# Two graph layers: the mixer's matmuls ahead of the scatter's, and layer 1's one-hot matrices read from memory

### Which function is being tuned?

```python
h = jnp.einsum('nf,fhd->nhd', x, W)
a_src = jnp.sum(h * att_src, axis=-1)
a_dst = jnp.sum(h * att_dst, axis=-1)
e = jax.nn.leaky_relu(a_src[src] + a_dst[dst], NEG_SLOPE)
e_max = jax.ops.segment_max(e, dst, num_segments=N)
e_exp = jnp.exp(e - e_max[dst])
denom = jax.ops.segment_sum(e_exp, dst, num_segments=N)
alpha = e_exp / (denom[dst] + 1e-16)
msg = h[src] * alpha[:, :, None]
out = jax.ops.segment_sum(msg, dst, num_segments=N)
```

### Which lines change?

In TensorE's step the mixer's matmuls come before all four scatter windows; before, three windows came ahead of the mixer and one behind it. Layer 0 still builds its one-hot matrices and transposes, and SyncE stores both to memory (256 KB and 128 KB a group). Layer 1 builds none: SyncE reads both back, into rings of 5 and 4 slots. The ring of transposes grows from 2 to 4 slots in both layers, and layer 1 has 4 banks for the scatter's sums where it had 3. Semaphores of earlier stages are cleared and freed ahead of each edge loop.

```diff
--- before.py
+++ after.py
@@ -70,6 +70,12 @@
         sem = self.nc.alloc_semaphore(name=self.name(name))
         self.semaphores.append(sem)
         return sem
+
+
+def retire_semaphores(nc, count):
+
+    nc.clear_and_free_semaphores(list(Memory.semaphores[:count]))
+    del Memory.semaphores[:count]
 
 
 def clear_semaphores(nc):
@@ -678,9 +684,10 @@
 
 
 
-    def __init__(self, nc, m, c, heads, ring, rows, win, scores, acc, self_loops):
+    def __init__(self, nc, m, c, heads, ring, rows, win, scores, acc, self_loops, hot_rows, hot_t_rows):
         self.nc, self.c, self.heads, self.ring, self.rows, self.win = nc, c, heads, ring, rows, win
         self.scores, self.acc, self.self_loops = scores, acc, self_loops
+        self.hot_rows, self.hot_t_rows, self.fetch = hot_rows, hot_t_rows, self_loops
         self.two = 2 * heads
         self.most, self.most_t, self.diag = m.sb("most", [P, heads]), m.sb("most_t", [heads, 1]), m.sb("diag", [heads, heads])
         self.z = m.sb("z", [P, NT, heads])
@@ -690,12 +697,16 @@
             self.own = m.sb("own", [P, NT, heads])
         self.got = m.sb("got", [128, ring, GW, D + self.two])
         self.hot = m.sb("hot", [128, 5, GW, 128])
-        self.off = m.sb("off", [128, GW, 128])
-        self.hot_t = m.sb("hot_t", [128, 2, GW, 128], BF16)
+        self.hot_t = m.sb("hot_t", [128, 4, GW, 128], BF16)
+        if not self.fetch:
+            self.off = m.sb("off", [128, GW, 128])
+            self.ps_t = m.ps("ps_t", [128, GW, 128])
+        self.hot_moved, self.hot_t_moved = [m.sem(f"hot_moved{r}") for r in range(5)], [m.sem(f"hot_t_moved{r}") for r in range(4)]
         self.dst_sum, self.both_ready = m.sb("dst_sum", [128, 2, GW, self.two]), m.sem("both_ready")
         self.both, self.logit = m.sb("both", [128, GW, self.two]), m.sb("logit", [128, 2, GW, heads])
-        self.ps_t, self.ps_d = m.ps("ps_t", [128, GW, 128]), m.ps("ps_d", [128, 512])
-        self.ps_m = m.ps("ps_m", [128, 3, 512])
+        self.ps_d = m.ps("ps_d", [128, 512])
+        self.sums = GW if self.fetch else 3
+        self.ps_m = m.ps("ps_m", [128, self.sums, 512])
         (self.bound_step, self.reduced, self.turned, self.diagonal, self.spread, self.table, self.own_logit,
          self.own_weight) = (m.sem(n) for n in "bound_step reduced turned diagonal spread table own_logit own_weight".split())
         self.acc_ready = m.sem("acc_ready")
@@ -723,6 +734,28 @@
                                     in_offset=bass.IndirectOffsetOnAxis(ap=src[:, j:j + 1], axis=0)
                                     ).then_inc(self.gathered[r], 16)
 
+    def save_hot(self, sp, g):
+        sp.wait_ge(self.hot_ready, 2 * g + 2)
+        sp.dma_start(self.hot_rows[g], self.hot[:, g % 5, :, :].rearrange("p w n -> p (w n)")).then_inc(self.hot_moved[g % 5], 16)
+        sp.wait_ge(self.hot_t_ready, g + 1)
+        sp.dma_start(self.hot_t_rows[g], self.hot_t[:, g % 4, :, :].rearrange("p w n -> p (w n)")
+                     ).then_inc(self.hot_t_moved[g % 4], 16)
+
+    def fetch_hot(self, sp, g):
+        if g >= 4:
+            sp.wait_ge(self.dst_ready, g - 3)
+        sp.dma_start(self.hot_t[:, g % 4, :, :].rearrange("p w n -> p (w n)"), self.hot_t_rows[g]
+                     ).then_inc(self.hot_t_moved[g % 4], 16)
+        if g >= 5:
+            sp.wait_ge(self.scattered, (g - 4) * GW)
+        sp.dma_start(self.hot[:, g % 5, :, :].rearrange("p w n -> p (w n)"), self.hot_rows[g]).then_inc(self.hot_moved[g % 5], 16)
+
+    def end_moves(self, sp):
+        for r in range(5):
+            sp.wait_ge(self.hot_moved[r], 16 * len(range(r, NG, 5)))
+        for r in range(4):
+            sp.wait_ge(self.hot_t_moved[r], 16 * len(range(r, NG, 4)))
+
     def turn_most(self, pe, ps_turned, ps_spread):
         c, H = self.c, self.heads
         pe.wait_ge(self.reduced, 1)
@@ -738,29 +771,36 @@
 
     def spread_dst(self, pe, g):
         numbers = self.buckets(mybir.EngineType.PE, g)
-        pe.wait_ge(self.hot_t_ready, g + 1)
+        if self.fetch:
+            pe.wait_ge(self.hot_t_moved[g % 4], 16 * (g // 4 + 1))
+        else:
+            pe.wait_ge(self.hot_t_ready, g + 1)
         if g == 0:
             pe.wait_ge(self.table, 1)
         else:
             pe.wait_ge(self.summed, g)
         for j in range(GW):
-            last = pe.matmul(self.ps_d[:, 3 * self.two * j:3 * self.two * (j + 1)], self.hot_t[0:P, g % 2, j, :],
+            last = pe.matmul(self.ps_d[:, 3 * self.two * j:3 * self.two * (j + 1)], self.hot_t[0:P, g % 4, j, :],
                              self.parts[0:P, bass.ds(numbers[j], 1), :], start=True, stop=True)
         last.then_inc(self.dst_ready, 1)
 
     def scatter(self, pe, g, windows):
         pe.wait_ge(self.weighed, g + 1)
+        if self.fetch:
+            pe.wait_ge(self.hot_moved[g % 5], 16 * (g // 5 + 1))
         wide = D + self.heads
         for j in windows:
             n = g * GW + j
-            if n >= 3:
-                pe.wait_ge(self.added, n - 2)
-            pe.matmul(self.ps_m[:, n % 3, 0:wide], self.hot[:, g % 5, j, :], self.got[:, g % self.ring, j, 0:wide],
+            if n >= self.sums:
+                pe.wait_ge(self.added, n - self.sums + 1)
+            pe.matmul(self.ps_m[:, n % self.sums, 0:wide], self.hot[:, g % 5, j, :], self.got[:, g % self.ring, j, 0:wide],
                       start=True, stop=True).then_inc(self.scattered, 1)
 
     def take_hot_t(self, act, g):
         act.wait_ge(self.hot_turned, g + 1)
-        act.copy(self.hot_t[:, g % 2, :, :], self.ps_t[:]).then_inc(self.hot_t_ready, 1)
+        if g >= 4:
+            act.wait_ge(self.hot_t_moved[g % 4], 16 * (g // 4))
+        act.copy(self.hot_t[:, g % 4, :, :], self.ps_t[:]).then_inc(self.hot_t_ready, 1)
 
     def raise_logits(self, act, g):
         act.wait_ge(self.logit_ready, g + 1)
@@ -817,6 +857,7 @@
         less, ones = self.column("less", g), self.c["ones"]
         if g >= 5:
             act.wait_ge(self.scattered, (g - 4) * GW)
+            act.wait_ge(self.hot_moved[g % 5], 16 * (g // 5))
         if g >= 1:
             act.wait_ge(self.hot_ready, 2 * g)
         for j in range(GW):
@@ -860,7 +901,7 @@
         elif self.self_loops:
             dve.wait_ge(self.acc_ready, self.heads + 2)
         dve.wait_ge(self.scattered, n + 1)
-        dve.tensor_tensor(at, at, self.ps_m[0:P, n % 3:n % 3 + 1, 0:D + self.heads], ALU.add).then_inc(self.added, 1)
+        dve.tensor_tensor(at, at, self.ps_m[0:P, n % self.sums:n % self.sums + 1, 0:D + self.heads], ALU.add).then_inc(self.added, 1)
 
 
 def edges_beside_mix(nc, edges, mix):
@@ -872,7 +913,17 @@
 
         @block.sync
         def _(sp):
-            mix.start_loads(sp)
+            if edges.fetch:
+                for g in range(4):
+                    edges.fetch_hot(sp, g)
+                mix.start_loads(sp)
+                for g in range(4, NG):
+                    edges.fetch_hot(sp, g)
+            else:
+                mix.start_loads(sp)
+                for g in range(NG):
+                    edges.save_hot(sp, g)
+            edges.end_moves(sp)
 
         @block.gpsimd
         def _(pool):
@@ -885,36 +936,40 @@
 
         @block.tensor
         def _(pe):
-            edges.turn_hot(pe, 0)
+            make = not edges.fetch
+            if make:
+                edges.turn_hot(pe, 0)
             edges.turn_most(pe, mix.banks[:, 2, :], mix.banks[:, 1, :])
             edges.spread_dst(pe, 0)
-            edges.turn_hot(pe, 1)
+            if make:
+                edges.turn_hot(pe, 1)
             edges.spread_dst(pe, 1)
-            edges.turn_hot(pe, 2)
+            if make:
+                edges.turn_hot(pe, 2)
             for g in range(NG):
                 if g + 2 < NG:
                     edges.spread_dst(pe, g + 2)
-                edges.scatter(pe, g, range(3))
-                if g + 3 < NG:
+                if make and g + 3 < NG:
                     edges.turn_hot(pe, g + 3)
                 mix.on_tensor(pe, g)
-                edges.scatter(pe, g, [3])
+                edges.scatter(pe, g, range(GW))
 
         @block.scalar
         def _(act):
-            for g in range(4):
-                edges.mark(act, g)
-            edges.take_hot_t(act, 0)
+            make = not edges.fetch
+            if make:
+                for g in range(4):
+                    edges.mark(act, g)
+                for g in range(3):
+                    edges.take_hot_t(act, g)
             edges.raise_own(act)
-            edges.take_hot_t(act, 1)
-            edges.take_hot_t(act, 2)
             edges.raise_logits(act, 0)
             for g in range(NG):
                 if g + 1 < NG:
                     edges.raise_logits(act, g + 1)
-                if g + 4 < NG:
+                if make and g + 4 < NG:
                     edges.mark(act, g + 4)
-                if g + 3 < NG:
+                if make and g + 3 < NG:
                     edges.take_hot_t(act, g + 3)
```

(6 more changed lines are left out.)

### Where does the old version spend its time?

How to read it: one execution, slowest core, us unless ns; L and a number is a source line. 1 busy time by engine, 2 the same in 40 slices (tenths; PEclk the granted TensorE clock), 3 DMA queues, 4 the chain that set the end, 5 groups by cost and what they waited for, 6 DMA issues and landing times. The chain is left out here.

```text
span 2774.4 us, 35554 instructions
## 1 busy us (share of the span) xinstructions
PE 1887.8 (68%) x8587; PEld 1395.7 (50%) x8588; DVE 1369.5 (49%) x3948; ACT 979.0 (35%) x2494; POOL 1280.6 (46%) x1406
## 2 busy tenths in 40 slices
PE   0696776776744399999950596778878887045980
PEld 0464555555534366676640354556656665044660
DVE  4446776777682323333323345546555566534221
ACT  0434755655613011111101233445555464131220
POOL 0326777777761011111127523657667576212435
PEclk9997989999975599999985798789989899555555
DMA  2003333333413511111122113333233233134333
GB/s 81 27 27 99 104 98 102 104 98 101 108 46 110 194 33 32 34 34 31 33 66 60 40 46 90 87 82 95 78 82 95 73 101 89 48 77 132 92 82 93
DMA packets 120935, 215.34 MB, mean 78 GB/s; under 512 B 27471, under 2 KB 85191, under 8 KB 120558
## 3 DMA queue, kind: packets, MB, share of 16 engines
q0 software_dynamic: 55248, 139.51, 19.1%
q1 hardware_dynamic: 65566, 74.44, 8.5%
HBM read 179.21 MB, written 34.58 MB: 77 GB/s over the span
## 5 line engine op out<-in xcount | busy, mean ns | idle before, releaser
L722 POOL DMA_INDIRECT b_got<-source_rows,win_src x832 | 868.6, 1044 | 400.2 <-issue 227.7
L758 PE MATMUL b_ps_m<-b_got,b_hot 128*128 128x264 f32 (+1 forms) x1664 | 523.2, 444 | 270.2 <-DVE b_got L853 270.2
L758 PEld LDWEIGHTS b_ps_m<-b_got,b_hot 128*128 128x128 f32 x1664 | 324.5, 213 | 335.2 <-DVE b_got L853 289.9
L863 DVE TENSOR_TENSOR l_acc<-l_acc,b_ps_m 125x264 f32 (+1 forms) x832 | 352.2, 423 | 143.4 <-PE b_ps_m L758 132.6
L823 ACT ACTIVATE b_off<-count,win_less 128x128 f32<-128x128 f32 x832 | 264.0, 389 | 78.0 <-PE b_ps_m L758 74.8
L853 DVE TENSOR_TENSOR b_got<-b_got 128x1024 f32<-128x1024 f32 x208 | 253.4, 1218 | 1.2 <-ACT b_got L767 1.2
L763 ACT CAST b_hot_t<-b_ps_t 128x512 bf16<-128x512 f32 x208 | 121.8, 586 | 299.4 <-PE b_ps_t L736 299.2
L1898 POOL COPY x_idx<-f_token 128x1 int32 (+1 forms) x115 | 21.1, 184 | 420.3 <-PE x_ps_x L1956 320.9
L1964 PE MATMUL x_ps_h<-f_w,x_xt 128*128 x448 | 203.9, 598 | 0.6 <-ACT x_xt L2011 0.6
L1982 PE MATMUL x_ps_y<-f_w,x_ht 128*128 x896 | 202.8, 379 | 1.1 <-DVE x_ht L2035 1.1
L1982 PEld LDWEIGHTS x_ps_y<-f_w,x_ht 128*128 128x128 f32 x896 | 165.9, 190 | 21.5 <-issue 1.3
(11 more groups left out here) (298 smaller groups left out, 3136.1 us busy)
## 6 DMA issues: line engine op xcount, KB each, us to landing
f_w<-in_L_ffn_W SPq DMA_DIRECT2D x16, 1024.0 KB, 12.5
results<-x_y SPq DMA_DIRECT2D x112, 128.0 KB, 1.7
b_got<-source_rows,win_src POOLq DMA_INDIRECT x832, 2.8
f_b<-in_L_ffn_b SPq DMA_DIRECT2D x1, 4096.0 KB, 21.3
normed_rows<-g_xs SPq DMA_DIRECT2D x10, 375.0 KB
source_rows<-p_row SPq DMA_DIRECT2D x25, 132.8 KB
source_rows<-p_row SPq DMA_DIRECT2D x25, 128.9 KB
x<-in_x SPq DMA_DIRECT2D x1, 3125.0 KB
```

The lines of the kernel that those rows point to most:

```text
L722: pool.indirect_dma_start(out=self.got[:, r, j, :], out_offset=None, in_=self.rows, in_offset=bass.IndirectOffsetOnAxis(ap=src[:, j:j + 1] ...
L758: pe.matmul(self.ps_m[:, n % 3, 0:wide], self.hot[:, g % 5, j, :], self.got[:, g % self.ring, j, 0:wide], start=True, stop=True).then_inc( ...
L863: dve.tensor_tensor(at, at, self.ps_m[0:P, n % 3:n % 3 + 1, 0:D + self.heads], ALU.add).then_inc(self.added, 1)
```

### What were the times without the change?

| what | value |
|---|---|
| median of 3 runs | 2771.71 us |
| the profiled execution's own time | 2776.15 us |
| its span in the profile | 2774.4 us |
| first to last scatter weight load | 235.7 to 2360.2 us |
| TensorE matmul, busy over the span | 1887.8 us, 68% |
| VectorE | 1369.5 us, 49% |
| GpSimd | 1280.6 us, 46% |
| ScalarE | 979.0 us, 35% |
| gathers of both layers (832) | 868.6 us busy, 1044 ns each |
| TensorE / GpSimd busy in 450 to 600 us (layer 0) | 102.36 / 118.09 us of 150 |
| TensorE / GpSimd busy in 1950 to 2100 us (layer 1) | 121.86 / 96.70 us of 150 |

### What was expected?

GpSimd's gathers were taken to bound layer 0 and TensorE's loop layer 1, until layer 1 meets the gathers' pace. Sum: 2771.7 - 75 + 4 = 2701 us, range 2665 to 2765 us.

### Faster or slower?

New time over old: 0.9733, so faster.

| | before | after |
|---|---|---|
| median of 4 runs each | 2771.86 us | 2695.03 us |
| lowest to highest | 2763.4 to 2777.97 us | 2693.47 to 2697.36 us |
| span of the profiled execution | 2774.4 us | 2692.8 us |
| scatter, first to last weight load, layer 0 | 235.7 to 806.0, 570.3 us | 237.0 to 805.2, 568.2 us |
| the same, layer 1 | 1724.6 to 2360.2, 635.6 us | 1721.4 to 2279.2, 557.8 us |

The ratio is 0.9733, 95% interval 0.9711 to 0.9755. The spans differ by 81.6 us, of which 77.8 us are layer 1's edge loop and 2.1 us layer 0's.

What follows compares the result with a forecast made beforehand.

Steps and rivals of the forecast that it cites:

- Layer 1 falls to the gathers' own pace, layer 0 gains nothing; 75 us: Layer 1's edge loop speeds up to layer 0's gather rate, 75 us taken from 73 to 102; layer 0 hardly waits for TensorE.
- TensorE's loop limits layer 1, and 0.70 us of transposes plus the filled wait free it: Layer 1's step: four transposes fewer (0.70 us) and mixer matmuls filling VectorE's wait exceed its 0.65 to 0.9 us lag.
- More transfers stay off the path: Both edge loops: 41 MB written in layer 0, 41 MB read in layer 1; DMA share 0.38 to about 0.6, costing nothing.
- The rival, 0.1 us more for every gather: Both layers: added transfers slow each of 832 gathers, 83 us come back, about 2784 us; slower was given 0.05.
- About 4 us for the last store and the semaphores: Added cost of the last store and of clearing semaphores: about 4 us.

Runs made afterwards that it cites:

- run 953: Not a run's label: 953 ns is the gather's median in the kernel after with every fourth gather replaced by a plain copy on SyncE's queue; measured 2490.12 us.

### Why was the prediction right, and where a step of it missed?

**Main cause.** Most of the gain came from layer 1's ScalarE no longer building the one-hot matrices, which stood in each step ahead of the mixer's copies out of the three banks that the mixer's matmuls write. What counted was not the activations' time but their place: results for later steps were made while TensorE, and through it the scatter, the gathers' slots and VectorE, waited for the copies. The runs that show it all have the mixer's matmuls ahead of the four scatter windows. With that order and nothing else changed the time was 2760.2 us, 12 us less than the 2772.5 us of before on the same chip. With ScalarE's mixer copies also moved ahead of the building it was 2700.1 us, without a byte stored or read. The kernel after, with the building put back on ScalarE unused, rose from 2695.0 to 2735.8 us; with the four transposes and their copy put back into layer 1 instead, it rose to 2705.2 us. So the building is worth 55 us beside the transposes and 41 us without them; the transposes with their copy are worth 24 us beside the building and 10 us without it. The gain ends where the gathers' pace is met.

With TensorE's old order kept and the stored matrices read, the time was 2722.4 us, 50 us less than before. The new order thus adds 27 us once building and transposes are gone, and 12 us while they are there. How the 50 us divide is open. In the old order ScalarE itself stood 130.7 us in layer 1's loop for TensorE's transposes and 71.2 us for the scatter, ahead of the mixer's copies. TensorE's busy time in the loop fell by 54 us (501.8 to 447.9 us) with these 50 us, while its idle time stayed (135 and 130 us). So there the transposes are a rival to the building, and no run separates them. The kernel with both orders of before was not run with ScalarE's order alone changed either.

**Layer 1 falls to the gathers' own pace, layer 0 gains nothing; 75 us.** Right. Layer 1's loop fell by 77.8 us (635.6 to 557.8), layer 0's by 2.1 us. In the kernel after GpSimd never stood more than 0.3 us ahead of a gather in 400 us of layer 1. That the gathers set the pace was read from equal counts in equal stretches (98 against 107 to 112 in 150 us) and from 64.6 us of waits in 400. With one gather of four issued from another engine, as a plain copy of as many bytes, the kernel took 2490.1 us. GpSimd's issue costs 1031 ns a gather at the mean, and about 0.3 us more until the next. The Trainium skill ("DMA: Bandwidth & Descriptors", section SWDGE vs HWDGE vs iDMA) states that the descriptors of a DMA from GpSimd are computed in software on GpSimd, and those of a DMA from SyncE made in hardware with a faster setup. The durations here are in line with it: SyncE's issue of the plain copy took 333 ns (layer 0, median; 432 ns in layer 1) and GpSimd's gather in the same run 953 ns (median). Where the descriptors were made no trace here shows.

**TensorE's loop limits layer 1, and 0.70 us of transposes plus the filled wait free it.** This step failed. It took the longest idle group of TensorE, 270.2 us before the scatter until VectorE's weighting, for the cause, and priced TensorE's own work at its full duration. Of the 270.2 us only 114.0 lay in layer 1; 156.1 us lay in layer 0, whose pace the same text put down to the gathers. Putting the four transposes back into layer 1, with their copy and one sum bank fewer, cost 10 us, not 73 us. Filling the wait by order alone gave 12 us: the wait for VectorE fell from 114.0 to 36.4 us, but the waits of the mixer's matmuls for ScalarE rose from 18.1 to 56.9 us, and TensorE's matmuls were busy 23 us longer. ScalarE's building was named in the prediction only in passing and given no price. The sum came out right because it was taken from the limit that layer 1 would meet and not from the pieces removed. That layer 1 would reach this limit was argued from the wrong pieces; that the change also took away the one that mattered most was luck.

**More transfers stay off the path.** Right. 82 MB more were moved, the DMA share in the loops rose to 0.59 to 0.61 (0.6 was forecast), a gather landed after 3.3 us instead of 2.8 us, and GpSimd's time for one did not rise (1044 to 1031 ns). VectorE's wait for gathered rows rose from 29.1 to 104.3 us in layer 0 and its loop became no longer. The rival, 0.1 us more for every gather, did not come.

**About 4 us for the last store and the semaphores.** Mis-sized: the first scatter came 1.3 us later (237.0 for 235.7), and behind layer 0's last scatter nothing was lost (918.6 us to layer 1's first before, 916.2 us after).

**What the stores and reads are worth.** With the two moves of order alone the time is 2700.1 us (ratio 0.9754, 0.9736 to 0.9771), with the stored matrices 2695.0 us (0.9733, 0.9711 to 0.9755). The medians lie 5 us apart and the intervals overlap, so nothing is shown to be left to the 82 MB.

### What carries over to other kernels?

An engine that is busy half of the time can hold a loop by the order of its queue: look at what it does between the event it waited for and the result that others wait for, and put first what is needed first and last what is needed steps later. Forecast a removal in a pipelined loop by the pace of the limit it will meet next (here 0.73 of a gather in a microsecond), and not by the durations removed. Reordering one engine alone may only turn its wait into a wait for the next engine (78 us less of one wait, 39 us more of another and 23 us more of matmuls, so 16 us in the loop), so move the partner with it.

### What did the runs show of the hardware?

- The issue of gathers, not their bytes, set 5.4 to 5.5 us a step: with a fourth of them as plain copies of consecutive rows on SyncE's queue, as many bytes went at 217 GB/s instead of 171 GB/s, and a step took 4.4 to 4.5 us.
- Transfers from SyncE's queue of 384 KB in each step of 5.4 us beside the gathers raised their landing from 2.8 to 3.3 us (median) and left their issue time alone. The faster pace was not the reason: with the two moves of order and no such transfers layer 1 kept that pace and the landing stayed at 2.8 us. The Trainium skill ("DMA: Bandwidth & Descriptors", section SWDGE vs HWDGE vs iDMA) states that each DMA engine takes the two kinds of queue in turn; a later landing at an unchanged issue time is in line with it.
- TensorE's mean granted clock in 150 us of layer 1 was 0.89 to 0.94 with its order alone changed, 0.94 to 0.98 with ScalarE's copies moved too, and 0.97 to 1.00 with the stored matrices and the transposes made again. What the clock cost behind one wait, with the order alone: eight matmuls of 128x375 took 2.69 us at 1.00 (2.4 GHz) where no wait stood ahead of them, and 5.34 us at 0.50 (1.2 GHz) after TensorE had stood 3.17 us for ScalarE. Over layer 1's loop the matmuls of this shape were busy 68.7 us with the order alone and 54.3 us with the copies moved too, so a shorter wait gave back time in the matmuls as well.
